# A graph layer in three passes over 25,000 edges: passes two and three carry changes of states instead of states

**Trace summary.** One profiled execution on the slowest core, in us unless ns is written; L12 is line 12 of the kernel. 1 busy time (PEld: TensorE's weight loads), 2 busy tenths in 40 slices (PEclk: granted clock), 3 DMA queues, 4 the chain that ended last, 5 costly groups with the idle time before them and its releaser, 6 DMA issues.

```text
span 1932.0 us, 31984 instructions
## 1 busy us (share of the span) xinstructions
PE 1680.2 (87%) x8402; PEld 1335.3 (69%) x8504; DVE 1569.0 (81%) x5781; ACT 1093.1 (57%) x2564; POOL 1152.9 (60%) x1214
## 2 busy tenths in 40 slices
PE   8897898989898888889898889899988888888886
PEld 3555777777777777777677777777876676666665
DVE  9998999999999999899888888888755556555554
ACT  1326888888888888888566566566522222222221
POOL 4004777777777777675344444444257777777775
PEclk9998999999999999999999999999989999999998
DMA  4235999999999999999799999999766666666663
GB/s 135 95 109 189 331 342 340 337 330 346 340 335 326 349 341 328 313 351 341 258 335 328 323 329 326 325 331 329 265 203 199 198 195 200 198 196 197 198 200 114
DMA packets 212888, 522.87 MB, mean 271 GB/s; under 512 B 40519, under 2 KB 41952, under 8 KB 212581
## 3 DMA queue, kind: packets, MB, share of 16 engines
q1 hardware_dynamic: 144309, 367.78, 54.2%
q0 software_dynamic: 53856, 127.06, 22.4%
q10 hardware_dynamic: 14544, 25.97, 3.8%
HBM read 290.08 MB, written 233.96 MB: 271 GB/s over the span
## 4 chain that ended last, share of the span: by engine, by line
PE 24%; POOL 16%; issue 8%; DMA 2%; DVE 0%; ACT 0%; SPq 0%; POOLq 0%; DVEq 0%
PE bank L1145 12%; POOL out L573 8%; POOL msg L526 8%; PE pair L1161 6%; PE bank L1134 3%; DMA msg<-states,idx_slots 2%; PE bank L1187 1%; PE bank L1141 1%; PE bank L1190 1%; PE bank L1175 0%; DMA rows<-states 0%; DVE rows L791 0%; PE bank L1180 0%; PE bank L1178 0%; DMA out<-osb,idx_out 0%
## 5 line engine op out<-in xcount | busy, mean ns | idle before, releaser
L1145 PE MATMUL bank<-W,hT 128*128 128x256 f32 x3136 | 743.8, 380 | 5.8 <-ACT hT L1000 0.5
L1145 PEld LDWEIGHTS bank<-W,hT 128*128 128x128 f32 x3136 | 598.0, 191 | 86.1 <-issue 0.3
L526 POOL DMA_INDIRECT msg<-states,idx_slots x396 | 381.7, 964 | 364.4 <-PE pair L1161 206.6
L526 POOL DMA_INDIRECT xe<-in_x,idx_ends_sb x396 | 377.5, 953 | 121.4 <-issue 116.4
L975 ACT ACTIVATE msg<-pair 1x258 f32<-1x258 f32 x591 | 218.2, 369 | 387.7 <-DMA msg<-states,idx_slots 192.8
L1161 PE MATMUL pair<-msg,S 128*128 128x258 f32 x1188 | 370.5, 394 | 51.0 <-issue 44.7
L526 POOL DMA_INDIRECT vv<-node_table,idx_tab x198 | 187.9, 949 | 208.3 <-DMA node_table<-tab 125.4
L1161 PEld LDWEIGHTS pair<-msg,S 128*128 128x128 f32 x1188 | 205.4, 192 | 118.7 <-issue 96.4
L629 DVE TENSOR_TENSOR osb<-bank,xin 128x512 f32<-128x512 f32 x392 | 269.3, 687 | 14.3 <-PE bank L1145 12.7
L641 DVE BATCH_NORM_STATS2 st<-xin 128x6 f32<-128x256 f32 x784 | 274.0, 412 | 2.5 <-DMA xin<-in_x 2.1
L1134 PE MATMUL bank<-ident,xn 128*128 128x128 f32 x1568 | 210.5, 277 | 75.1 <-ACT xn L991 75.1
(11 more groups left out here) (155 smaller groups left out, 1952.3 us busy)
## 6 DMA issues: line engine op xcount, KB each, us to landing
xin<-in_x SPq DMA_DIRECT2D x196, 512.0 KB, 6.1
out<-osb SPq DMA_DIRECT2D x196, 512.0 KB, 6.8
states<-vout SPq DMA_DIRECT2D x198, 258.0 KB, 5.6
rows<-states SPq DMA_DIRECT2D x198, 258.0 KB
states<-msg SPq DMA_DIRECT2D x99, 258.0 KB, 7.0
own_x<-xe ACTq DMA_DIRECT2D x99, 256.0 KB
xe<-own_x SPq DMA_DIRECT2D x99, 256.0 KB, 3.4
xe<-in_x,idx_ends_sb POOLq DMA_INDIRECT x396
```

What stands on the lines that cost most here:

```text
L526: pool.indirect_dma_start(out=to, out_offset=None, in_=table, in_offset=bass.IndirectOffsetOnAxis(ap=index, axis=0), bounds_check=bound, o ...
L1145: last = t.matmul(mm[k][:, j * D:(j + 1) * D], hT[:, d % 2, k, o:o + P], W123[:, c, :], start=False, stop=j == 1 and c == DC - 1)
```

**Old kernel.**

| what | value |
|---|---|
| time, median of 3 runs | 1933.08 us (1931.12 to 1940.03) |
| profiled execution | 1933.83 us, its span 1932.0 us |
| busy share of the span | PE 87%, PEld 69%, DVE 81%, POOL 60%, ACT 57% |
| moved by DMA | 522.87 MB, 271 GB/s over the span |
| 200 to 900 us (pass one) | PE 626.35, DVE 655.90, ACT 603.93, POOL 518.56 us busy; DMA share 0.99, 336 GB/s |
| 980 to 1350 us (pass two) | PE 331.80, DVE 314.79, ACT 222.29, POOL 161.04 us busy; DMA share 0.96, 329 GB/s |
| 1380 to 1900 us (pass three) | PE 442.09, DVE 306.40, ACT 119.56, POOL 378.49 us busy; DMA share 0.63, 200 GB/s |
| what DVE waited for, 1000 to 1340 us | 42.0 us before the sums of L791, released by ACT's copy of the carry row (L975) |

**Task.**

```python
def gcn_layer(x, W, b, src, dst, num_nodes):
    deg = segment_sum(ones, dst)
    dinv = where(deg > 0, rsqrt(deg), 0.0)
    norm = dinv[src] * dinv[dst]
    h = x @ W
    return segment_sum(h[src] * norm[:, None], dst) + b

src, dst = concat(src, loop), concat(dst, loop)      # self edges
h = relu(layernorm(x))
h = gcn_layer(h, W1, b1); h = gcn_layer(h, W2, b2); h = gcn_layer(h, W3, b3)
x = x + h
h = relu(layernorm(x))
return x + h @ Wsparse      # Wsparse is 256x256, filled from edges with both ends under 256
```

**Modification.** Passes two and three hold, in `change1` and `change2`, how far a node's state has moved from the one before, instead of the states themselves. A node that is the target of no edge has a change that follows from its own state alone, so its row is not read: its index lies beyond the table and the gather's bound drops it, and its column of `S` has weight 0. The store of the plain messages, the table `plain` and the index lists for it are gone. In pass one DVE forms one more scale per step (`gain_done`), and the update subtracts. In pass three the update puts the state together from the normalised row (which ACT forms again with two Relus), both changes (`changes[1]` is loaded as well) and the sum in PSUM.

```diff
-        states = nc.dram_tensor("states", (3 * T, R), F32).ap()
-        V = [None, states[0:T, :], states[2 * T:3 * T, :]]
-        plain = states[T:2 * T, :]
+        changes = [None] + [nc.dram_tensor(f"change{k}", (T, R), F32).ap() for k in (1, 2)]
...
     # SyncE
-                sp.dma_start(own[:, p, :, :], V[k - 1][edge_rows(e), :].rearrange("(p u) r -> p u r", p=P))\
+                sp.dma_start(own[:, p, :, :], changes[k - 1][edge_rows(e), :].rearrange("(p u) r -> p u r", p=P))\
                     .then_inc(own_ld[p], 16)
+                if k == 3:
+                    sp.dma_start(hd[:, p, :, :], changes[1][edge_rows(e), :].rearrange("(p u) r -> p u r", p=P))\
+                        .then_inc(first_ld[p], 16)
...
-                if k == 1:
-                    sp.wait_ge(ps_ready, 2 * e + 8 + 2)
-                    sp.dma_start(plain[edge_rows(e), :].rearrange("(p u) r -> p u r", p=P), msg[:, p, :, :])\
-                        .then_inc(plain_st[p], 16)
...
-                if edge_pass(es[2]) == 3:
-                    load_own_x(es[2])
+                if edge_pass(es[0]) == 3:
+                    load_own_x(es[0])
...
     # GpSimd
-                    slots = idx_slots if k == 2 else idx_slots3
                     for u in range(2):
-                        gather(msg[:, p, u, :], states[0:2 * T, :] if k == 2 else states, slots[:, e % STEPS, u:u + 1], v_ld[p])
+                        gather(msg[:, p, u, :], changes[k - 1], idx_slots[:, e % STEPS, u:u + 1], v_ld[p], slot_bound)
...
     # VectorE, in a step of pass one
+                if k2 == 1:
+                    v.scalar_tensor_tensor(vv[:, r, 12:14], vv[:, r, 12:14], 1.0 - EPS, rs(r)[:, 12:14], ALU.subtract, ALU.mult)\
+                        .then_inc(gain_done, 1)
...
     # VectorE, update of a step of pass three
                     v.tensor_copy(al[:, q3(e), :, 2], root_all[:, e % STEPS, :])
+                    j = e % STEPS
+                    rest = xe[:, p, 0:2, :]
+                    dve.wait_ge(first_ld[p], 16 * uses(2 * STEPS, e))
+                    dve.wait_ge(h_ready, j + 1)
+                    named(v.tensor_tensor(rest, rest, hd[:, p, :, 0:D], ALU.subtract), less_first, j)
+                    for u in range(2):
+                        last = v.scalar_tensor_tensor(xe[:, p, u, :], own[:, p, u, 0:D], less_all[:, j, u:u + 1], xe[:, p, u, :],
+                                                      ALU.mult, ALU.add)
+                    named(last, less_second, j)
+                    if e % STEPS == STEPS - 1:
+                        dve.wait_ge(ps_ready, 2 * e + 8 + 2)
+                    else:
+                        dve.wait_ge(carry_ready, 2 * e + 3)
+                    v.tensor_tensor(t1[:, e % 2, :, 0:D], rest, pairs[e % 2][:, :, 0:D], ALU.subtract).then_inc(sums_used, 1)
+                    return
                 for u in range(2):
...
-                    to = t1[:, e % 2, u, 0:D + 1] if k == 3 else vout[:, p, u, 0:D + 1]
+                    to = vout[:, p, u, 0:D + 1]
-                    scale = rs(e + 2)[:, 12 + u:13 + u] if k == 1 else inv_all[:, e % STEPS, u:u + 1]
-                    last = v.scalar_tensor_tensor(to, mine[:, p, u, 0:D + 1], scale, b[u][:, 0:D + 1], ALU.mult, ALU.add)
+                    scale = vv[:, e + 2, 12 + u:13 + u] if k == 1 else inv_all[:, e % STEPS, u:u + 1]
+                    last = v.scalar_tensor_tensor(to, mine[:, p, u, 0:D + 1], scale, b[u][:, 0:D + 1], ALU.mult,
+                                                  ALU.subtract if k == 1 else ALU.add)
...
     # ScalarE, a step of pass three
+                if k1 == 3:
+                    j, p = e1 - 2 * STEPS, e1 % SLOTS
+                    act.wait_ge(h_scales, 1)
+                    act.wait_ge(xd_ld[p], 16 * uses(2 * STEPS, e1))
+                    act.wait_ge(sums_used, e1 + 1)
+                    for u in range(2):
+                        last = a.activation(xe[:, p, u, :], xe[:, p, 2 + u, :], ACT.Relu, scale=rs_edges[:, j, 6 + u:7 + u],
+                                            bias=vv[:, j, 6 + u:7 + u])
+                    last.then_inc(h_ready, 1)
...
                     p = e % SLOTS
-                    wait_past(act, plain_st[p], 16 * turns(e))
                     act.wait_ge(sums_used, e + 1)
```

More of the change, by code:

```diff
@@ L119, in gnn @@
         idx_slots = sb("idx_slots", [P, STEPS, 2], I32)
-        idx_slots3 = sb("idx_slots3", [P, STEPS, 2], I32)
         idx_out = sb("idx_out", [P, STEPS, 2], I32)
-        plain_rows = sb("plain_rows", [P, STEPS, 2])
         prev_sb = sb("prev_sb", [P, STEPS, 2], I32)
@@ L130, in gnn @@
         colkey = sb("colkey", [P, TILES])
-        shift = sb("shift", [P, STEPS, 2])
         degs = sb("degs", [P, STEPS, 2])
@@ L136, in gnn @@
         inv_all = sb("inv_all", [P, STEPS, 2])
+        less_all = sb("less_all", [P, STEPS, 2])
         root_all = sb("root_all", [P, STEPS, 2])
@@ L152, in gnn @@
         yyv = sb("yyv", [P, 14])
-        nb = sb("nb", [P, 2, 8])
+        nb_dense = sb("nb_dense", [P, 2, 4])
         xe = sb("xe", [P, SLOTS, 4, D])
@@ L180, in rs, with nb @@
             return rs_edges[:, r, :] if r < STEPS + 2 else rs_dense[:, r - STEPS - 2, :]
+        def nb(r):
+            return vv[:, r, :] if r < STEPS + 2 else nb_dense[:, r - STEPS - 2, :]
         digits = early[:, 0:4 * HT].bitcast(I32).rearrange("p (k n) -> p k n", k=4)
@@ L199, in gnn @@
         own_ld = sems("own_ld", SLOTS)
-        plain_st = sems("plain_st", SLOTS)
+        first_ld = sems("first_ld", SLOTS)
         ox_st = sems("ox_st", SLOTS)
@@ L253, in gnn @@
         root_ready = sem("root_ready")
+        gain_done = sem("gain_done")
+        h_scales = sem("h_scales")
+        h_ready = sem("h_ready")
+        less_first = sem("less_first")
+        less_second = sem("less_second")
         slots_ready = sem("slots_ready")
@@ L428, in store_edges @@
                 sp.wait_ge(sums_used, e + 1 + 4)
-                sp.dma_start(V[k][edge_rows(e), :].rearrange("(p u) r -> p u r", p=P), vout[:, p, :, :])\
+                sp.dma_start(changes[k][edge_rows(e), :].rearrange("(p u) r -> p u r", p=P), vout[:, p, :, :])\
                     .then_inc(v_st[k][p], 16)
-                if k == 1:
-                    sp.wait_ge(ps_ready, 2 * e + 8 + 2)
-                    sp.dma_start(plain[edge_rows(e), :].rearrange("(p u) r -> p u r", p=P), msg[:, p, :, :])\
-                        .then_inc(plain_st[p], 16)
             def step(es, d, c):
@@ L517, in _ @@
             pool.memset(last_sb[0:1, 0:1], -1).then_inc(s_mem, 1)
-            pool.iota(plain_rows[:, :, :], [[2 * P, STEPS], [1, 2]], base=T, channel_multiplier=2,
-                      allow_small_or_imprecise_dtypes=True).then_inc(s_mem, 1)
-            pool.wait_ge(s_mem, 17)
+            pool.wait_ge(s_mem, 16)
             pool.sem_inc(s_const, 1)
             node_bound = pool.to_reg(NP_ - 1)
+            slot_bound = pool.to_reg(T - 1)
             pool.wait_ge(s_idx, 80)
@@ L556, in step @@
                             pool.wait_ge(v_st[k - 1][q], 16 * all_uses(k - 1, q))
-                            pool.wait_ge(plain_st[q], 16 * all_uses(1, q))
-                        pool.wait_ge(slots_ready, 8)
+                        pool.wait_ge(slots_ready, 1)
                     pool.wait_ge(ps_ready, 2 * e + 2)
-                    slots = idx_slots if k == 2 else idx_slots3
                     for u in range(2):
-                        gather(msg[:, p, u, :], states[0:2 * T, :] if k == 2 else states, slots[:, e % STEPS, u:u + 1], v_ld[p])
+                        gather(msg[:, p, u, :], changes[k - 1], idx_slots[:, e % STEPS, u:u + 1], v_ld[p], slot_bound)
                 if edge_pass(es[4]) == 3:
@@ L712, in step @@
                     dve.wait_ge(scale_ready, e + 1)
+                if k2 == 1:
+                    v.scalar_tensor_tensor(vv[:, r, 12:14], vv[:, r, 12:14], 1.0 - EPS, rs(r)[:, 12:14], ALU.subtract, ALU.mult)\
+                        .then_inc(gain_done, 1)
                 if n:
-                    v.scalar_tensor_tensor(nb[:, q, 0:n], both[:, 0:n, 0], -0.5, rs(r)[:, 0:n], ALU.mult, ALU.mult)\
+                    v.scalar_tensor_tensor(nb(r)[:, 0:n], both[:, 0:n, 0], -0.5, rs(r)[:, 0:n], ALU.mult, ALU.mult)\
                         .then_inc(nb_ready, 1)
@@ L729, in step @@
                     j, p3 = e3 - 2 * STEPS, e3 % SLOTS
-                    dve.wait_ge(xd_ld[p3], 16 * (j // SLOTS + 1))
+                    dve.wait_ge(xd_ld[p3], 16 * uses(2 * STEPS, e3))
                     if j < SLOTS:
@@ L744, in slots_and_weights @@
             def slots_and_weights():
-                v.tensor_tensor(idx_slots[:, :, :], vv[:, 0:STEPS, 9:12:2], plain_rows[:, :, :], ALU.min).then_inc(slots_ready, 1)
+                slots = vv[:, 0:STEPS, 9:12:2]
+                v.tensor_copy(idx_slots[:, :, :], slots).then_inc(slots_ready, 1)
```

(28 more changed lines are left out.)

**Outcome.** New time over old: 1.0206, so slower.

| | before | after |
|---|---|---|
| time, median of 4 runs each | 1932.91 us (1931.12 to 1940.03) | 1974.07 us (1972.45 to 1974.76) |
| profiled execution's span | 1932.0 us | 1970.7 us |

The ratio is 1.0206, 95% interval 1.0188 to 1.0225: slower by about 41 us, where 16 us were forecast. The direction was forecast, the size was not.

What follows compares the result with a forecast made beforehand. VectorE was taken to bound pass one, a TensorE, ScalarE and VectorE loop pass two, GpSimd pass three, met or passed by VectorE. 1933 + 10 - 4 + 10 gave about 1949 us, between 1923 and 1980 us 8 times in 10.

Steps and rivals of the forecast that it cites:

- the forecast's term for pass three: Pass three: VectorE's longer loop meets or passes GpSimd's 5.2 us a step; 0 to 30 us more, likeliest 10 us.
- the store taken off the DMA queues gives nothing: Pass one: removing the store of plain messages takes 25.5 MB off queues VectorE doesn't wait for; counted as nothing.
- the strongest way to the other side: Passes one and two: DMA really paces them, up to 135 us back, ending near 1815 us; faster by over 0.5%: 0.18.
- One small operation more in pass one: Pass one: one more two-column VectorE operation per step, 161 ns partly hidden by overlap; 7 to 16 us over 99 steps.
- GpSimd paced pass three: Pass three: two gathers and two scatters take GpSimd 5.2 us a step; leaving rows out shortens nothing there.
- VectorE's loop in pass three: Pass three: VectorE's update loop grows from 4.11 us to 5.2 to 5.5 us; 0 to 30 us more, likeliest 10 us.
- the 256-column operations were priced at 0.35 us: Pass three's update: two new VectorE operations, 0.35 us each by the spacing of the statistics, up to 0.5 us each.
- Pass two was put at 0 to 5 us less: Pass two: sparser gathers relieve the DMA, but nothing in its loop waits for it; 0 to 5 us less, summed as 4.
- room for its two Relus: Pass three: ScalarE can take its two added Relus; no time was counted for them.

**Why the prediction was right in direction and wrong in size.**

The change cost 41 us (1932.91 to 1974.07 us, ratio 1.0206), where 16 us were forecast. The main cause is work added to two loops that VectorE paces after the change: in pass three a 512-column subtraction and two 256-column operations a step, without which the kernel took 18.7 us less, and in pass one a two-column operation a step, without which it took 14.5 us less. Left out together they gave 33.0 of the 41 us. The rest went with the gathers of passes two and three, which the change gave a bound that drops rows: with the bound taken away and every row read again as well, the time was that of before (ratio 1.0002).

The step that failed is the forecast's term for pass three: 0 to 30 us, likeliest 10, where pass three grew by 25.5 us. Of the 22.7 us by which the profiled executions missed the forecast, pass three has 15.5 us, the turns between the passes, which had no term, 4.4 us, pass one 2.5 us and pass two 1.6 us; 1.3 us were won ahead of pass one.

Point by point:

- That the store taken off the DMA queues gives nothing, because VectorE doesn't wait for it, was right. The DMA share of pass one fell from 0.99 to 0.92 and the pass grew by 12.5 us; with VectorE's additions out and the relief kept, the kernel still took 1941.0 us, above the 1932.9 us of before. So the strongest way to the other side, a gain of up to 135 us because the DMA was near full, was a busy share that hardly anybody waited for: VectorE's waits for transfers were 1.9 us between 400 and 800 us before. (The store is 26.2 MB, 99 times 264,192 bytes, not 25.5 MB; nothing hangs on it.)
- One small operation more in pass one was put at 7 to 16 us, likeliest 10: the measured 14.5 us lie in that span, near its upper end. The allowance for overlap was too kind. VectorE runs a chain of small dependent operations there, each about 160 ns, and the new one stands in the middle of it: from the start of the operation ahead of it (L711 before, L710 after) to the start of the sums that wait for it, the timeline near 400 us shows 0.45 us, where it was 0.29 us. The usual step went from 6.6 to 6.75 us.
- That GpSimd paced pass three, and that rows left out shorten nothing on it, was right, but only half the price. A gather of 128 rows took 0.945 us without a bound and 1.00 us with it, although the bound drops more than three quarters of its rows (40.8 of 52.3 MB, from 2 x 198 gathers of 128 rows of 1,032 bytes). The queue's packet count, 53,856, didn't change: it goes with the issues (99 scatters fewer made it 49,104, 48 to an issue of 128 rows) and not with the rows that move. The Trainium skill says in Perfetto Trace Analysis, section What "DMA-bound" means, that a sequencer track solid with DMA slices shows descriptor generation and not data movement; this trace agrees: the queue moved 86.24 MB instead of 127.06 MB, and its issues became no shorter.
- VectorE's loop in pass three was put at 5.2 to 5.5 us, meeting or passing GpSimd's 5.2 us, for 0 to 30 us more, likeliest 10. This is the step that failed; its mechanism was right and its likeliest size wrong. The loop is 5.38 us without gathers beside it and 5.42 us with them, 0.26 us a step over before, 25.5 us over the pass. Four sizes add up to the difference, each times some 98 steps. The middle of the forecast's own loop, 5.35 us, is 0.15 us over 5.2 us, which is 15 us and not 10. The old step was taken as 5.2 us where its mean was 5.16 us (4 us). The loop came out at 5.38 and not 5.35 us (3 us). And a step beside the gathers takes 5.42 us instead of 5.38 us, another 4 us, which the forecast didn't have. Within the loop the 256-column operations were priced at 0.35 us, the spacing of statistics that read one operand and follow each other without a wait; the new ones read two operands from SBUF, the next operation waits for them, and the pair takes 0.91 us up to the start of its successor. The nearer row stood beside it: the sums taken out, the same operation on 257 columns, took 1.01 us for the pair. Summed as measured, 0.71 + 0.91 + 0.69 us in and 1.01 us out make +1.30 us, near the upper bound of the estimate, 1.37 us, and far from the lower, 1.07 us.
- That VectorE leads and GpSimd follows in the changed kernel, although both looked full, was shown by leaving out one of the two scatters of a step: GpSimd then waited 124 of 400 us for VectorE and the step stayed at 5.41 us.
- Pass two was put at 0 to 5 us less, counted as 4: it took 2.4 us less, but the turn to pass three took 3.7 us more, so the 4 us set off against the loss were not there. ScalarE was said to have room for its two Relus; in the steps it has (157 us busy of 400), but at this turn VectorE waits 2.74 us for the first of them, ahead of its subtraction:

```profile
1418.76 0.69 DVE L795 TENSOR_TENSOR xe<-xe,hd 128x512 f32<-128x512 f32 x1 [2.74 <-ACT xe L1077]
```

**What to carry to other kernels.**

Before an operation is moved onto the second-fullest engine, write out that engine's loop in a step in which the fullest engine didn't hold it (here 4.11 us, with a mean step of 5.16 us): the difference, 1.05 us, is all that is free, and what goes beyond it is paid in each of the 99 steps. Here the loop grew by 1.27 us, 0.22 us too much, and the step by 0.26 us. Price an added operation by a row with the same operands and the same waits, to the start of its successor, and take the upper bound where it stands in a chain of dependent operations. Bytes saved were worth little here, where hardly a wait of the pacing engine ended in a transfer. And GpSimd's time for an indirect transfer was paid by the issue: leaving out rows by a bound didn't shorten it, and only leaving out an issue took work off GpSimd.

**What the runs showed of the hardware that was not expected.**

The gather with a bound that drops rows is dearer on GpSimd than the one without that reads them all, 1.00 against 0.945 us, and the queue counts as many packets for it. Whether the bound or the dropped rows cost the 0.05 us stays open.

Some instructions of VectorE and GpSimd that run side by side in the changed kernel end together, and one of them is then longer than elsewhere. In its timeline two of VectorE's copies (0.15 us elsewhere) end at 1604.13 and 1604.14 us, just after the gather beside them (1603.09 + 1.01 = 1604.10), and the scatter that begins at 1604.40 us takes 1.15 us and ends with VectorE's pair of two-operand operations (1604.69 + 0.88 = 1605.57). Of the 198 scatters 95 take over 1.1 us, and each of them ends within 0.02 us of such a pair.

```profile
1603.09 1.01 POOL L527 DMA_INDIRECT msg<-change,idx_slots  x1 [0.30 <-issue]
1604.40 1.15 POOL L572 DMA_INDIRECT out<-osb,idx_out  x1 [0.30 <-issue]
1605.86 0.99 POOL L572 DMA_INDIRECT out<-osb,idx_out  x1 [0.31 <-issue]
```

```profile
1603.81 0.32 DVE L789 COPY al<-rows 128x4 f32<-128x4 f32 x1
1603.88 0.26 DVE L790 COPY al<-root_all 128x2 f32<-128x2 f32 x1
1603.94 0.71 DVE L795 TENSOR_TENSOR xe<-xe,hd 128x512 f32<-128x512 f32 x1
1604.69 0.88 DVE L797 SCALAR_TENSOR_TENSOR xe<-rows,less_all,xe 128x256 f32<-128x256 f32 x2
```

With one scatter of each step left out, the copies are back at 0.15 us and `S` at 337 ns (449 ns in the changed kernel). The Trainium skill, in SBUF — State Buffer, section Who interferes with whom, says that VectorE shares its second pair of SBUF ports with GpSimd, and that between a VectorE instruction in a two-port mode and GpSimd whichever issues first holds the pair for a whole instruction. The ends of the copies fit that, if they run in such a mode; no run here isolates it, nor why the scatter ends with the pair of two-operand operations. In the changed kernel both engines show 5.42 us a step and neither shows a wait for the other, which is why busy shares couldn't tell the leader. The price is small: 5.42 us a step, against 5.38 us in the step without gathers.
